# Cross-attention in a decoder layer: transposes moved directly behind the scores, six heads late instead of four, and value products nine heads late instead of seven

**Profiler page.** How to read it: one execution, slowest core, us unless ns; L and a number is a source line. 1 busy time by engine, 2 the same in 40 slices (tenths; PEclk the granted TensorE clock), 3 DMA queues, 4 the chain that set the end, 5 groups by cost and what they waited for, 6 DMA issues and landing times. The chain is left out here.

```text
span 1321.8 us, 30663 instructions
## 1 busy us (share of the span) xinstructions
PE 1099.4 (83%) x11152; PEld 823.1 (62%) x11152; DVE 794.5 (60%) x1780; ACT 573.7 (43%) x1695; POOL 621.4 (47%) x819
## 2 busy tenths in 40 slices
PE   5993778878885649999999999999437999999993
PEld 3451556666663436666666666666336888888883
DVE  1377565455436566877777777777674444444445
ACT  1441111111100128888888888888431222222222
POOL 2133866656314317787777777777476000000000
PEclk8986575756555759999999999999757999999997
DMA  3000000000002032000000000000330000000001
GB/s 96 0 0 1 1 2 2 3 2 2 2 2 68 1 110 52 25 16 22 18 16 24 16 24 16 18 22 1 49 48 1 1 1 1 0 0 0 1 0 63
DMA packets 58061, 24.02 MB, mean 18 GB/s; under 512 B 39168, under 2 KB 57920, under 8 KB 57984
## 3 DMA queue, kind: packets, MB, share of 16 engines
q1 hardware_dynamic: 57984, 22.96, 7.0%
HBM read 16.66 MB, written 2.10 MB: 14 GB/s over the span
## 5 line engine op out<-in xcount | busy, mean ns | idle before, releaser
L1375 POOL TENSOR_TENSOR E<-E,RI 128x512 f32<-128x512 f32 x256 | 263.6, 1040 | 99.8 <-DVE RI L1431 99.4
L1294 PE MATMUL psU<-AT,Z 128*64 128x256 f32 x1024 | 138.6, 391 | 9.0 <-DVE x L1427 8.9
L1894 DVE TENSOR_TENSOR up_early<-up_early,e 128x512 f32<-128x512 f32 (+1 forms) x68 | 46.7, 687 | 157.8 <-PE e L1808 149.7
L1861 ACT ACTIVATE up_early<-e 128x512 f32<-128x512 f32 (+1 forms) x68 | 40.6, 598 | 216.2 <-PE e L1808 216.2
L1457 POOL MEMSET ln3eps<- 128x1 f32 x1 | 0.1, 98 | 278.9 <-POOLq L1784 278.9
L1305 DVE COPY AT<-psA 128x512 f32<-128x512 f32 x128 | 88.5, 692 | 61.5 <-PE psA L1281 60.5
L1824 PE MATMUL e<-down_parts,HH 128*128 128x256 f32 (+1 forms) x544 | 108.9, 283 | 0.7 <-DVE HL L1873 0.7
L1808 PE MATMUL e<-XTH,UH 128*128 128x512 f32 (+1 forms) x256 | 101.8, 397 | 2.0 <-PEq L1598 1.9
L1808 PE MATMUL e<-XTH,UL 128*128 128x512 f32 (+1 forms) x256 | 100.8, 394 | 0.0
L1808 PE MATMUL e<-XTL,UH 128*128 128x512 f32 (+1 forms) x256 | 100.3, 392 | 0.0
L1281 PEld LDWEIGHTS psA<-ident,E 64*128 64x128 f32 x2048 | 73.7, 139 | 33.1 <-issue 23.1
(11 more groups left out here) (335 smaller groups left out, 3374.5 us busy)
## 6 DMA issues: line engine op xcount, KB each, us to landing
x_tok<-in_x_dram SPq DMA_DIRECT2D x2, 2048.0 KB, 8.3
XX<-x SPq DMA_DIRECT2D x64, 64.0 KB, 2.0
CC<-in_ctx_dram SPq DMA_DIRECT2D x64, 64.0 KB, 2.1
up_late<-in_L_ffn_w_up_dram SPq DMA_DIRECT2D x6, 512.0 KB, 7.1
down<-in_L_ffn_w_down_dram SPq DMA_DIRECT2D x1, 2048.0 KB, 8.7
out_dram<-x SPq DMA_DIRECT2D x4, 512.0 KB, 4.2
up_early<-in_L_ffn_w_up_dram SPq DMA_DIRECT2D x2, 512.0 KB, 10.7
nm_w<-in_L_attn_nm_w_dram SPq DMA_DIRECT2D x2, 128.0 KB, 4.9
```

Of the source, the lines that this page charges most:

```text
L1294: mm = pe.matmul(rows(psU, d)[:, :], Z[:, qa % 2, jb, h * HD:(h + 1) * HD], AT[:, (a + d) % RA, jb, :], start=ha == 0 and jb == 0, stop=ha ...
L1375: pool.tensor_tensor(E[:, k % RE, :, :], E[:, k % RE, :, :], RI[:, k % RE, :].unsqueeze(2).broadcast_to((P, 2, NKEY)), ALU.mult).then_inc( ...
L1861: act.activation(SG[0:rows(c), c % 2, :], bk[2 * (c % 2)][P - rows(c):P, :], ACT.Silu).then_inc(sg_ok, 1)
L1894: dve.tensor_tensor(h, SG[0:rows(c), c % 2, :], bk[2 * (c % 2) + (c < NC)][0:rows(c), :], ALU.mult)\
```

**Old kernel.**

| | before |
|---|---|
| time, median of 3 runs | 1331.05 us (1328.63 to 1336.22) |
| profiled execution, its own time | 1324.77 us |
| profiled execution, its span | 1321.8 us |
| TensorE matmuls busy, whole span | 1099.4 us (83%) |
| VectorE, ScalarE, GpSimd busy, whole span | 794.5, 573.7, 621.4 us |
| 500 to 600 us: TensorE, VectorE, ScalarE, GpSimd busy | 94.59, 76.32, 87.18, 78.26 us |
| 800 to 900 us: the same | 95.61, 76.90, 87.31, 78.62 us |

**Task.**

```python
q = jnp.einsum('oc,bcn->bon', Wq, x)
kv = jnp.einsum('oc,bcm->bom', Wkv, context)
k, v = jnp.split(kv, 2, axis=1)
q, k, v = (split_heads(q), split_heads(k), split_heads(v))
sim = jnp.einsum('bhdi,bhdj->bhij', q, k)
attn = jax.nn.softmax(sim, axis=-1)
out = jnp.einsum('bhij,bhdj->bhid', attn, v)
...
return jnp.einsum('oc,bcn->bon', Wout, out) + bout[None, :, None]
```

**Modification.** The transposes trail the scores by six heads instead of four, the copies of the transposes likewise, and the value products by nine slots instead of seven (`ADD` is an odd number, since they stand in odd slots). TensorE's waits for the transposes now stand ahead of the slot's scores, the transposes directly behind the scores, and the piece of Z or y behind the transposes. The slots in which VectorE reads `psU` follow `ADD`: they were the slots 6 and 14 of an iteration and are now 8 and, in the next iteration, 0. The loop's tail behind the last iteration grows from 7 to 9 slots on TensorE.

```diff
-    TURN, COPY, ADD = 4, 4, 7
+    TURN, COPY, ADD = 6, 6, 9
...
             def slot(it, k, first, last):
                 q, hh = divmod(k, 8)
+                t = k - TURN
+                turn = t % 2 == 0 and (not first or t >= 0) and t < 16
+                if turn:
+                    pe.wait_ge(norm_done, it * 16 + (t + 2))
+                    if not first or t >= 2:
+                        at_wait(pe, it, t - 2)
                 if k < 16 and hh % 2 == 0:
...
                     mm.then_inc(sim_ready, 1)
-                t = k - TURN
-                if t % 2 == 0 and (not first or t >= 0) and t < 16:
-                    pe.wait_ge(norm_done, it * 16 + (t + 2))
-                    if not first or t >= 2:
-                        at_wait(pe, it, t - 2)
-                if k < 16 and hh % 2 == 0:
-                    if hh in Z_AT:
-                        z_piece(it, q, Z_AT.index(hh))
-                    if hh in Y_AT and not (last and q == 1):
-                        y_piece(it + q, 1 - q, Y_AT.index(hh), True)
-                if t % 2 == 0 and (not first or t >= 0) and t < 16:
+                if turn:
                     for d in range(2):
...
                     mm.then_inc(t_psum, 1)
+                if k < 16:
+                    if hh in Z_AT:
+                        z_piece(it, q, Z_AT.index(hh))
+                    if hh in Y_AT and not (last and q == 1):
+                        y_piece(it + q, 1 - q, Y_AT.index(hh), True)
                 a = k - ADD
```

**Effect.** The edit cost 0.75% of the run time.

The change made the kernel slower: 1340.57 us (median of 8 runs, 1338.84 to 1343.11) against 1328.77 us (median of 8 runs, 1327.86 to 1336.22), a ratio of 1.0075 with a 95% interval of 1.0054 to 1.0096. The profiled execution took 1338.96 us, its span is 1337.2 us.

The account below looks back on a forecast made before the run. TensorE sets the attention stage's pace, and the change closes a ring of 3.29 us a plain pair. About 0.28 us per four pairs, 32 times, gives 9 us, plus perhaps 1 us of drain: 1341 us, range 1327 to 1354.

Parts of the forecast that it names:

- the ring: Attention stage: scores wait for ScalarE's copy behind the newest exponential; 3.29 us a plain pair, 0.07 more than TensorE's own period.
- two long parts: In a plain pair: 1.02 us from scores to maxima, then 2.22 us until ScalarE's copy ends.
- The link that was too short: From the end of ScalarE's copy to the next scores: 0.05 us, an estimate for the semaphore.
- The pairs behind y: Pairs behind a y piece: maxima 0.22 us late, 0.07 absorbed, so about 3.43 us, counted as +0.21 us.
- The pair with the read-out of `psU`: Attention pair where VectorE reads `psU`: stays bound by VectorE, 0.07 us gained.
- the wait for y: TensorE's 4.4 us wait between 600 and 800 us for y's low half: disappears, mostly becoming a longer `psU` wait.
- The sum: Attention stage: four pairs, +0.07 +0.07 +0.21 -0.07, about 0.28 us; 32 such groups give 9 us.
- the drain: The longer drain was to add perhaps 1 us.
- Its rival: Attention stage: transposes behind the scores let VectorE copy earlier, both waits vanish, 18 us less the ring's cost, 1320 us; faster 0.16.

**Why the prediction was right.**

**The main cause.** The change made TensorE wait, before it starts a pair's scores, for ScalarE's copy of transposes made one pair earlier, and ScalarE makes that copy only after the exponential of the newest scores. That closes a ring of scores, maxima, exponential, copy and next scores. In the kernel after it takes 3.44 us from the scores of a plain pair (one that nothing else stretches) to the next, where TensorE needed 3.23 us before, and an iteration of eight pairs takes 28.47 us instead of 27.40. With this one wait put behind ten of the pair's twelve score products, and all the rest of the change left, the iteration took 27.33 us and the kernel 1329.4 us, the time of the kernel before (ratio 1.0015, 0.9973 to 1.0058). With the wait left in its place and ScalarE's copy put ahead of its exponential instead, the iteration took 26.21 us and the kernel 1303.9 us (0.9841 of before, 0.9779 to 0.9903). So it is the ring, not the wait's place as such, nor the lateness, nor the order of the transposes.

**What the prediction had right.** It said that the ring would close and that its two long parts are 1.02 us, from the scores' start to the maxima, and 2.22 us, from the maxima to the end of ScalarE's copy. Both were read from the trace of the kernel before; the trace after has 1.02 and 2.23. It forecast 1341 us, and 1340.57 us was measured.

**The link that was too short.** The way from the end of ScalarE's copy to the next scores was put at 0.05 us, an estimate for the semaphore that tells TensorE of the copy. It took 0.19 us in the plain pairs after, and the same with this wait alone moved ahead in the kernel before. So a plain pair grew by 0.21 us, not by 0.07. The semaphore was not the error: in the pair whose scores start at 652.48 in the trace after, TensorE's wait ended 0.04 us behind the end of the copy. What the prediction left out is what still stands in TensorE's own queue behind that wait: one more instruction (652.39 to 652.42, for the next of the program's waits), the first load of weights (652.47) and the product. With no such instruction in between, as in plain pairs of the kernel before with both waits ahead of the scores, 0.10 us passed; with two or three, in other pairs of the kernel after, 0.30 and 0.43 us. No run changed that number alone.

**The pairs behind y.** The fourth and the eighth pair of an iteration were to be slower than plain ones, 3.43 us, because their maxima come late behind the low half of y (0.2 us later than in plain pairs before). In the trace after their maxima are not late (1.02 us behind the scores' start), since the longer pairs ahead of them took up all of the lateness, and not 0.07 us of it (where pairs took 3.08 us, these maxima came 0.35 us late). They take 3.44 and 3.68 us: the fourth takes what every plain pair takes, and that it met the number is luck; the eighth ends with the three instructions in TensorE's queue. The third pair, with two, takes 3.55 us.

**The pair with the read-out of `psU`.** It was said to stay bound by VectorE and to gain 0.07 us a time, with the wait for y turning into a longer wait for the read-out. The wait for y did vanish (4.4 us in 200 us to nothing), the one for the read-out grew (4.0 to 8.2 us), and the pair went from 3.9 and 4.0 us by turns to 3.8 and 3.6: the right way, and more than said.

**The sum.** The prediction counted 0.28 us for four pairs, 9 us in the stage and 1 us in the drain. The attention stage grew by 16.5 us in the traces; 28.47 less 27.40 is 1.07 us an iteration, 0.53 for four pairs. In the prediction's terms, the three pairs without the read-out were to grow by 0.35 us together and grew by 0.76, the link being 0.20 us longer a pair on the mean than said; the pair with it was to shrink by 0.07 and shrank by 0.23. The measured medians differ by 11.8 us, 7 to 13 us by the interval. That the forecast met the time within half a microsecond is luck: the stage's growth was undersized, and the 10 us were added to 1331.05 us, the median of three runs, where eight runs have 1328.77. The difference of the medians is smaller than the stage's growth for reasons that can be counted: in the trace after, the part ahead of the stage was 1.1 us shorter, and what the time holds beyond the span 1.2 us less; and the traced execution of the kernel before was 4.0 us faster than its median, that of the kernel after 1.6. Whole times also carry a stretch behind the stage that the change doesn't touch and that lasted from 69.7 to 79.2 us in the traces, longer where TensorE's mean granted clock in it was lower (0.61 in the shortest, 0.52 in the longest). The two traces compared here both have 69.9 us there, so their 16.5 us are the attention's own.

**What the prediction left out.** Its rival was a faster kernel at 1320 us: transposes directly behind the scores would let VectorE copy earlier, and the waits would vanish. The gain of the new order is real, but of another kind: with the ring open a plain pair takes 3.08 us instead of 3.23, since TensorE gets through the same matmuls of a pair sooner in this order. The ring hid all of it. With the waits moved late it was eaten by the wait for the read-out of `psU`, which grew to 13.5 us in 200 us; with ScalarE's copy ahead of the exponential it came through, and the stage took 422.4 us against 442.0 before.

**The lateness.** Six heads instead of four cost 0.25 us an iteration with the old order of TensorE, 3.4 us in the stage. But four heads leave no room for waits ahead of the scores: with four, the old order and both waits ahead of the scores the kernel took 1382.9 us, since GpSimd's scaling, delayed by its splits of the inputs, was then the last to come (scaling ended at 640.62, ScalarE's copy at 639.97, scores started at 640.97). In the kernel after, the scaling ended 3.3 us or more ahead of the scores.

The Trainium skill, Perfetto Trace Analysis (section "Optimization Strategy"), says that the same gap repeating on the engine that should be saturated "can mean there isn't enough SBUF/PSUM for the next tile to be allocated". The trace agrees as far as the gap (14.7 us in 200 us ahead of the scores) stands at a wait for the single pair of buffers `psA`; but it closed with the same buffers, by a change of ScalarE's order alone, and more buffers were not tried.

**What to carry to other kernels.**

Before a wait is moved ahead of work, follow the signal that it waits for back through the order of the other engine. If that engine, ahead of the signal, does something that needs this same work of one turn earlier, a ring has closed, and the ring's length, not the engine's own time, is the new period. Count in that length what stands in the waiting engine's queue between the wait and the work: here that was 0.15 of the 0.19 us. Such a ring can be opened at either end, by a later wait or by an earlier signal; here the earlier signal made the stage 19.6 us shorter than before (442.0 to 422.4), and the later wait only gave back the loss. A wait for several signals is as late as the last of them, and which is last changes with the lateness: each should be moved by itself.

**What the runs showed of the hardware that was not expected.**

TensorE's sequence of a pair takes 3.08 us with the transposes between the scores and the piece, and 3.23 us with the piece between the scores and the transposes, at the same clock (1.00) and with the same matmuls. Most of the difference lies at the group behind the scores: it starts 0.81 us behind their start when it is the transposes (656.48 to 657.29 with ScalarE's copy ahead of its exponential) and 0.90 us when it is the piece (645.85 to 646.75 in the kernel before). The rest lies in the transposes (16 of them in 0.66 us, after 0.71 us). In the trace scores and transposes have the shape 64*128, the piece 128*128 and the value products 128*64, so the new order has three changes of shape in a pair and the old one four; whether that is the reason was not tested.

From the end of ScalarE's copy to the first score product that waited for it, 0.19 us passed in plain pairs of the kernel after and of the one with this wait alone ahead, and 0.10 us with both waits ahead in the old order. In all of them TensorE's wait ended 0.04 us behind the copy, and what differs behind it in the traces is one more instruction in TensorE's queue. From the end of VectorE's work on the low half of y to the y piece that waited for it, 0.05 us passed in the kernel before (653.54 to 653.59).
